# Masks inside the rotation products, small operations moved to GpSimd, split VectorE items and a new order in a two-layer attention kernel

## The chip, the cores and the metric

The kernel runs on one core of a Trainium2 chip. The metric is device time in microseconds. Before the change three runs took 602.8 us in the median (596.18 to 603.39). A core has five engines with an instruction queue each: TensorE (PE, matrix products), VectorE (DVE), ScalarE (ACT), GpSimd (POOL) and SyncE (SP, which here issues all transfers). They meet only through semaphores. An engine works through its queue in order, so an instruction that waits holds back all that stand behind it.

## The reference, cut to what matters

Sixteen sequences of 256 rows with 128 channels pass two layers. Layer 0 is a linear attention with a Taylor feature map over a context of 64 rows, joined with a windowed softmax attention (16 heads of 8, window 64); layer 1 is a cross attention to the same context (16 heads of 64) with rotary positions and a key mask, and a layer norm.

```python
# layer 0
q = xn @ Wq;  kv = encoder_out @ Wkv;  kv_win = xn @ Wwin       # xn = rmsnorm(x)
linear_out = (q_phi . kv_state) / (q_phi . k_state + EPS_DEN)    # phi: 1, x, x x^T / 2 of q @ Wqf, k @ Wkf
window_out = softmax(where(allowed, q k_win / sqrt(8), min)) @ v_win
x = x + concat([linear_out, window_out]) @ Wout
# layer 1
q, k, v = x @ Wq, ctx @ Wk, ctx @ Wv;  q = rope(q);  k = rope(k)
scores = where(mask, q k / 8, -1e9);  out = (softmax(scores) @ v) @ Wo
y = (x + out - mean) * rsqrt(var + 0.001) * gamma + beta
```

## The kernel before

The sixteen sequences ("batches") pass a pipeline of four stages, and step s works on stage L of batch s, A of batch s-1, B of batch s-2 and C of batch s-3. **L** loads a sequence and takes its RMS norm. **A** makes the projections of layer 0, splits them into three bf16 parts (`hi`, `mid`, `lo`) and lets SP write these to a scratch in DRAM and read them back in another layout (`qst`, `kst`, `qlin`, `klin`). **B** is the attention of layer 0 for two tiles of 128 rows (j = 0, 1). **C** is the attention of layer 1 for two tiles and the layer norm. **P** makes the keys and values of layer 1 for two batches at once, so it stands in even steps only; even and odd steps alternate from step 4 to step 15.

The work of a step is a list of items (`B.s0:1` is item s0 of stage B, tile 1). Each engine walks the same list and does its own part of every item; the list is written out by hand in `ORDERS` for each kind of step ("even", "odd", and steps 1, 2, 3, 16, 17). So the list alone sets the order on every engine. Items that need PSUM take the next of eight banks (`ring`), in the list's order: PE fills it and raises `ring_filled`, an engine drains it and raises `ring_drained`, and the item eight places later may fill the bank only then.

The names that matter:

- `B.s0` to `B.s3` scores of the window, of which DVE takes the maxima into `mx` (L990 of the profile); `B.m` transposes the maxima on PE (L629), ACT and DVE write them to `feat`, SP sends them into `qst` (L478), and `B.t0` to `B.t3` make the scores again, transposed and less the maximum (L634, L638).
- `B.o` on PE; `B.norm` on DVE takes the reciprocal (L999) and multiplies (`comb`, L1003); `B.cT` transposes `comb` (L670); `B.op` multiplies by Wout (L675), DVE adds the residual (`x1`, L1008); `B.xT` transposes that (L679), and DVE splits it into two parts `x1U` and `x1L` (L870, L1015), which the products `C.q0` to `C.q3` of the next step read.
- `C.q0` to `C.q3` queries of layer 1: ACT copies the rotated halves into `qs` (L851), DVE multiplies by the cosines into `qT` (L1023), GpSimd multiplies `qs` by the sines (L1133). For q0 and q2 DVE adds the two in the items `C.r0`, `C.r2` (L1039), for q1 and q3 GpSimd does (L1137).
- `C.s0`, `C.s1` scores (L702, L704), DVE's maximum and difference (L1044, L1051), ACT's exponential (L856), `C.n0`, `C.n1` DVE's sum and its reciprocal (L1058, L1061) and GpSimd's product (L1143), `C.p0`, `C.p1` transposes (L711), `C.y` values (L719) and then on DVE four operations that each need the one before: z, stats, mv, veps (L1065 to L1074). GpSimd raises `veps` to -1/2 and `C.fin` writes the output.
- `P.k0`, `P.k1` keys: DVE first multiplies the two rotation tables by the mask column `mcol` (L974, L975, into `coskm`, `sinkm`), then rotates (L896, L899); GpSimd adds the two products into `ka`.
- `K.m` the mask row (L984) and in `L.norm` the mean square `ms` (L914), both on DVE. GpSimd takes `ms` to the power -1/2 (L1119).

## Time and profile before

| What | Value |
|---|---|
| Median of 3 runs (range) | 602.8 us (596.18 to 603.39) |
| The profiled execution's own time | 598.1 us |
| Its span | 596.3 us |
| Granted TensorE clock, mean | 0.989 of full speed |
| PE busy | 536.6 us, 90% |
| DVE busy | 482.0 us, 81% |
| ACT busy | 406.5 us, 68% |
| POOL busy | 275.1 us, 46% |
| Share of the chain that ended last on PE, on DVE | 68%, 16% |
| DMA queue | 58.17 MB, 57.5% of 16 engines' span |

An engine's busy time is the union of its instructions' records. A matmul's end is modelled and lies past the start of the next one, so on PE lost time is read from the distances between starts: an idle time that a row shows in brackets is less than what was lost. "<-DVE x L1008" names what released the engine.

### The profile page before, as it was taken

What the parts mean: (1) busy time and instruction counts of PE and PEld (TensorE: products, weight loads), DVE (VectorE), ACT (ScalarE), POOL (GpSimd) and SP (SyncE); (2) the same over time, 40 slices, a digit from 0 to 9 for tenths busy, and PEclk for the clock granted to TensorE, in tenths of its full rate; (3) what the DMA queues carried; (4) which work ended last, traced back from release to release, by engine and by line L of the source; (5) the groups of instructions that cost most, each with busy time, mean ns of one, the idle gap of its engine ahead of it and who ended that gap; (6) DMA issues with size and microseconds to landing.
All of it is one profiled execution on the core that took longest, in us unless ns stands there. A gap on an engine that the chain in (4) does not pass through costs nothing.

```text
span 596.3 us, 17205 instructions
## 1 busy us (share of the span) xinstructions
PE 536.6 (90%) x6349; PEld 450.8 (76%) x6349; DVE 482.0 (81%) x1118; ACT 406.5 (68%) x953; POOL 275.1 (46%) x305
## 2 busy tenths in 40 slices
PE   2497999999999999999999999999999999998964
PEld 2375777787888878787888877887878878796854
DVE  6472777889698897889698897889698887978784
ACT  2355784968586885968586884968576884967531
POOL 2132335555364544555364544555463544546233
PEclk9999999999999999999999999999999999999978
DMA  6789464295917666295827656295916856390100
GB/s 204 148 110 141 99 105 74 84 112 141 123 51 113 115 121 78 83 111 140 121 56 112 116 119 80 83 111 135 133 48 95 133 115 94 95 114 19 27 4 15
DMA packets 151129, 59.27 MB, mean 99 GB/s; under 512 B 83334, under 2 KB 148614, under 8 KB 151046
## 3 DMA queue, kind: packets, MB, share of 16 engines
q1 hardware_dynamic: 151046, 58.17, 57.5%
q8 instruction: 52, 0.85, 0.7%
q14 instruction: 31, 0.25, 0.2%
HBM read 33.23 MB, written 16.25 MB: 83 GB/s over the span
## 4 chain that ended last, share of the span: by engine, by line
PE 68%; DVE 16%; issue 7%; ACT 4%; DMA 2%; SPq 1%; POOL 1%; DVEq 0%; POOLq 0%; ACTq 0%
PE ring L719 9%; PE ring L704 8%; PE ring L648 5%; PE ring L503 4%; PE ring L610 4%; PE ring L613 4%; PE ring L505 4%; PE ring L634 4%; PE ring L504 3%; PE ring L638 3%; DVE mx L990 3%; PE ring L711 3%; PE ring L656 2%; PE ring L702 2%; PE ring L670 2%
## 5 line engine op out<-in xcount | busy, mean ns | idle before, releaser
L1143 POOL TENSOR_TENSOR pex<-pex,rsum 128x512 f32<-128x512 f32 x64 | 66.6, 1051 | 134.8 <-DVE rsum L1061 134.5
L1133 POOL TENSOR_TENSOR qs<-qs,sinT 128x512 f32<-128x512 f32 x60 | 76.4, 1288 | 68.8 <-ACT qs L851 68.8
L851 ACT COPY qs<-ring 64x512 f32<-64x512 f32 x128 | 74.3, 581 | 40.1 <-PE ring L505 34.2
L990 DVE TENSOR_REDUCE mx<-ring 128x4 f32<-128x512 f32 x128 | 80.7, 673 | 0.3 <-PE ring L613 0.3
L827 ACT ACTIVATE pt<-ring 128x512 f32<-128x512 f32 x128 | 69.3, 594 | 4.0 <-PE ring L638 2.4
L704 PEld LDWEIGHTS ring<-kbd,qT 128*128 128x128 f32 x512 | 68.9, 196 | 2.3
L860 ACT COPY pT<-ring 128x512 f32<-128x512 f32 x64 | 36.9, 586 | 48.3 <-PE ring L711 48.1
L704 PE MATMUL ring<-kbd,qT 128*128 128x128 f32 x512 | 69.0, 279 | 0.0
L719 PE MATMUL ring<-vo,pT 128*128 128x128 f32 x512 | 63.8, 278 | 2.6 <-ACT pT L860 2.2
L719 PEld LDWEIGHTS ring<-vo,pT 128*128 128x128 f32 x512 | 59.7, 192 | 5.2 <-issue 4.4
L856 ACT ACTIVATE pex<-pex 128x512 f32<-128x512 f32 x64 | 39.7, 631 | 24.8 <-DVE pex L1051 24.8
L1044 DVE TENSOR_REDUCE mx<-ring 128x8 f32<-128x512 f32 x64 | 43.7, 682 | 11.5 <-PE ring L704 11.5
L638 PEld LDWEIGHTS ring<-qst,kst 114*128 114x128 bf16 x512 | 39.5, 97 | 15.8
L613 PEld LDWEIGHTS ring<-kst,qst 112*128 112x128 bf16 x512 | 39.5, 97 | 15.7
L1058 DVE TENSOR_REDUCE lsum<-pex 128x8 f32<-128x512 f32 x64 | 42.8, 669 | 9.7 <-ACT pex L856 9.7
L634 PE MATMUL ring<-ident_b,window 128*128 128x512 bf16 x128 | 48.8, 381 | 1.9 <-DMA qst<-feat 1.9
L638 PE MATMUL ring<-qst,kst 114*128 114x128 bf16 x512 | 49.6, 218 | 0.0
L613 PE MATMUL ring<-kst,qst 112*128 112x128 bf16 x512 | 49.5, 218 | 0.0
L610 PE MATMUL ring<-window,ident_b 128*128 128x512 bf16 x128 | 48.9, 382 | 0.7 <-DVE pex L1051 0.7
L1023 DVE TENSOR_TENSOR qT<-ring,cosT 128x512 f32<-128x512 f32 x64 | 42.9, 677 | 5.3 <-ACT qs L851 4.2
L1137 POOL TENSOR_TENSOR qT<-qT,qs 128x512 f32<-128x512 f32 x30 | 44.0, 1467 | 4.5 <-DVE qT L1023 0.4
L1051 DVE TENSOR_TENSOR pex<-ring,mx 128x512 f32<-128x512 f32 x64 | 44.0, 687 | 1.5
(162 smaller groups left out, 1364.4 us busy)
## 6 DMA issues: line engine op xcount, KB each, us to landing
vo<-vpair SPq DMA_DIRECT2D x32, 256.0 KB, 4.0
qst<-stack SPq DMA_DIRECT2D x32, 192.0 KB, 6.1
kst<-stack SPq DMA_DIRECT2D x16, 384.0 KB, 8.8
qlin<-stack SPq DMA_DIRECT2D x32, 192.0 KB, 6.2
...
```

The lines of the kernel that those rows point to most:

```text
L610: mm(r, ident_b[:, :], window[:, j, :, :].broadcast_to([128, 4, 128]), start=True, stop=False)
L613: last = mm(r[:, 128 * k:128 * k + 128], qst[p][0:KS, h, j, :, :].rearrange("r e t -> r (e t)"), kst[p][0:KS, h, 128 * j:128 * j + 128], s ...
L634: mm(r, window[:, j, 0, :], ident_b[:, :].rearrange("k (a t) -> k a t", a=1).broadcast_to([128, 4, 128]), start=True, stop=False)
L638: last = mm(r[:, 128 * k:128 * k + 128], kst[p][0:KT, h, 128 * j:128 * j + 128], qst[p][0:KT, h, j, :, :].rearrange("r e t -> r (e t)"), s ...
L704: last = mm(r[:, 128 * k:128 * k + 128], qT[:, 4 * i + k, 128 * j:128 * j + 128], kbd[p][:, 4 * i + k, :], start=False, stop=k == 3)
L719: last = mm(r[:, 0:128], pT[:, k // 4, k % 4, :], vo[p][:, k, :], start=k == 0, stop=k == PAIRS - 1)
L827: nc.scalar.activation(pt[:, j, 4 * g:4 * g + 4, :].rearrange("r h t -> r (h t)"), r, ACT.Exp, scale=float(HD0) ** -0.5).then_inc(ring_dra ...
L851: last = cp(qs[64 * e:64 * e + 64, n % 2, :], r[64 - 64 * e:128 - 64 * e, :])
L990: v.tensor_reduce(out=mx[:, j, 4 * g:4 * g + 4], in_=r.rearrange("t (h r) -> t h r", r=128), axis=AX.X, op=ALU.max).then_inc(ring_drained[ ...
L1051: v.tensor_tensor(out=pex[:, i, :].rearrange("t (h s) -> t h s", s=S), in0=ring[:, bank, :].rearrange("t (h s) -> t h s", s=S), in1=top, o ...
L1133: g.tensor_tensor(out=part, in0=part, in1=sin, op=ALU.mult).then_inc(c_qp, 1)
L1143: g.tensor_tensor(out=pex[:, i, :].rearrange("t (h s) -> t h s", s=S), in0=pex[:, i, :].rearrange("t (h s) -> t h s", s=S), in1=rs, op=ALU ...
```

## The change

It has four parts.

1. `coskm` and `sinkm` and their semaphore are gone. The rotation of the keys reads the plain tables and takes the mask column as a scalar: each of its three products becomes one `scalar_tensor_tensor`, (source x mask) x table. SP's reload of `mcol` then waits for GpSimd's sum of the keys (`k_kr`) where it waited for the masked tables (`k_cos`).
2. `ms` of `L.norm` and the mask row of `K.m` are made by GpSimd.
3. Dependent pairs on DVE are items of their own: `B.comb` behind `B.norm`, `B.xL` behind `B.xT`, `C.v0`, `C.v1` behind `C.n0`, `C.n1`, and `C.st`, `C.mv`, `C.ve` behind `C.y`.
4. Waits that another wait already implies are left out. Of instructions that only wait, the built program has 535 on PE (637 before), 130 on DVE (486), 118 on ACT (408), 82 on POOL (82) and 47 on SP (47).

All seven lists of `ORDERS` are written anew. No item's arithmetic changes otherwise, and the matmuls are the same 4539 in another order. Cut to its core:

```diff
     "even": items("""
-        A.xT:0 B.s0:0 B.s1:0 B.s2:0 B.s3:0 C.q0:0 C.q1:0 B.s0:1 C.r0:0 A.enc:0 B.s1:1 B.m:0 B.lin0:0
...
+        A.xT:0 B.s0:0 B.s1:0 B.s2:0 K.m:1 B.s3:0 C.q0:0 C.q1:0 P.v0:1 P.v1:1 B.lin0:0 B.s0:1 C.r0:0
+        A.enc:0 A.qk:0 A.rest:0 B.lin1:0 B.s1:1 B.m:0 A.load:0 B.s2:1 B.s3:1 B.lin2:0 B.lin3:0 C.q2:0 C.r2:0
...
     "odd": items("""
-        B.t2:1 B.t3:1 B.o:0 C.d0:1 A.w1:0 B.norm:0 C.p1:0 C.e0:1 C.s1:1 C.d1:1 C.n0:1 A.w2:0 B.cT:0
-        C.e1:1 B.pv:1 C.n1:1 C.y:0 B.o:1 B.norm:1 B.op:0 C.p0:1 C.p1:1 A.rd:0 C.fin:0 B.cT:1 L.xs:1
-        C.y:1 B.op:1 B.xT:0 A.vw:0 B.xT:1 C.fin:1"""),
...
+        A.xT:0 B.s0:0 B.s1:0 B.s2:0 C.q0:0 B.s3:0 C.q1:0 C.r0:0 B.s0:1 A.enc:0 A.qk:0 B.m:0 K.vo:1
+        A.rest:0 B.lin0:0 L.load:0 C.q2:0 B.s1:1 B.s2:1 A.w0:0 B.lin1:0 C.q3:0 A.emid:0 B.lin2:0 B.s3:1 B.lin3:0
+        A.mid:0 C.s0:0 K.m:1 B.t0:0 A.w1:0 C.r2:0 B.t1:0 C.d0:0 B.m:1 B.t2:0 B.t3:0 A.vw:0 C.e0:0
...
+        B.comb:1 C.y:0 C.st:0 C.p0:1 C.mv:0 B.cT:1 C.p1:1 B.xT:0 C.ve:0 B.xL:0 C.fin:0 L.xs:1 B.op:1
+        C.y:1 C.st:1 C.mv:1 C.ve:1 B.xT:1 B.xL:1 C.fin:1"""),
...
-                        wait(sp, k_cos, b.same(2, 0))
+                        wait(sp, k_kr, b.same(2, 0))
...
-                        for g in range(4):
-                            drained(pe, ring_drained, st, f"B.s{g}", j, own=bank)
+                        drained(pe, ring_drained, st, "B.s3", j, own=bank)
...
-                for n in range(4):
-                    drained(pe, ring_drained, st, f"B.t{n}", j, own=bank)
+                drained(pe, ring_drained, st, "B.t3", j, own=bank)
...
-                        for n in range(2):
-                            pe.wait_ge(c_qr[n], b.at(2, i + 1))
+                        if j == 0:
+                            for n in range(2):
+                                pe.wait_ge(c_qr[n], b.at(2, i + 1))
...
-                v.tensor_tensor(out=pairs(dst_a), in0=pairs(src), in1=cos.broadcast_to([128, 4, 2 * HD1]), op=ALU.mult)
+                v.scalar_tensor_tensor(out=pairs(dst_a), in0=pairs(src), scalar=mcol[:, :], in1=cos.broadcast_to([128, 4, 2 * HD1]),
+                                       op0=ALU.mult, op1=ALU.mult)
...
-                    if name == "L.norm":
-                        dve.wait_ge(a_ssq, b.at(2, 2))
-                        v.tensor_scalar(ms[:, :], ssq[:, :], 1.0 / D, 1e-6, ALU.mult, ALU.add).then_inc(a_ms, 1)
...
-                            v.tensor_scalar(coskm[:, :], cosk[:, :], mcol[:, :], None, ALU.mult).then_inc(k_cos, 1)
-                            v.tensor_scalar(sinkm[:, :], sink[:, :], mcol[:, :], None, ALU.mult).then_inc(k_cos, 1)
-                            dve.wait_ge(k_cos, b.same(2, 2))
...
-                        filled_before(dve, ring_filled, st, "B.cT", j)
+                    if name == "B.comb":
+                        bank, fill = st.ring("B.o", j)
...
+                    if name == "C.st":
+                        bank, fill = st.ring("C.y", j)
                         dve.wait_ge(c_z, b.tile(1, j, 1))
                         v.bn_stats(stats[:, :], z[:, :]).then_inc(ring_drained[bank], 1)
...
                     if name == "L.norm":
+                        pool.wait_ge(a_ssq, b.at(2, 2))
+                        g.tensor_scalar(ms[:, :], ssq[:, :], 1.0 / D, 1e-6, ALU.mult, ALU.add).then_inc(a_ms, 1)
...
+                    if name == "K.m":
+                        pool.wait_ge(in_m[p], b.same(32, 32))
+                        g.tensor_scalar(mrow[p][0:3, :], mrow_u[p][:, :], -1.0, big3[:, :], ALU.add, ALU.mult).then_inc(k_mrow, 1)
```

**PE, the last third of an odd step** (line numbers of the changed kernel are a few higher or lower: L670 is L672 there, L675 L677, L679 L681, L711 L713, L719 L721, L541 is A.vw). Before:

```order
L719 MATMUL ring<-vo,pT 128x128 x8
L662 MATMUL ring<-ident,lT 128x128 x2
L665 MATMUL ring<-ident,oT 128x128 x2
L675 MATMUL ring<-wout_s,combT 128x128 x2
L711 MATMUL ring<-ident,pex 128x128 x8
L670 MATMUL ring<-ident,comb 128x128 x2
L719 MATMUL ring<-vo,pT 128x128 x8
L675 MATMUL ring<-wout_s,combT 128x128 x2
L679 MATMUL ring<-ident,x 128x128
L541 MATMUL ring<-wwin_s,xnT 128x128 x2
L679 MATMUL ring<-ident,x 128x128
L526 MATMUL ring<-ident,xs 128x128 x2
```

With the change:

```order
L677 MATMUL ring<-wout_s,combT 128x128 x2
L664 MATMUL ring<-ident,lT 128x128 x2
L667 MATMUL ring<-ident,oT 128x128 x2
L721 MATMUL ring<-vo,pT 128x128 x8
L713 MATMUL ring<-ident,pex 128x128 x4
L672 MATMUL ring<-ident,comb 128x128 x2
L713 MATMUL ring<-ident,pex 128x128 x4
L681 MATMUL ring<-ident,x 128x128
L677 MATMUL ring<-wout_s,combT 128x128 x2
L721 MATMUL ring<-vo,pT 128x128 x8
L681 MATMUL ring<-ident,x 128x128
L531 MATMUL ring<-ident,xs 128x128 x2
```

The product by Wout of tile 1 (the second `wout_s` row) now stands ahead of the second group of eight `vo` products instead of behind it, so 8 matmuls lie between it and the transpose of `x`, where 2 (A.vw) and another transpose did. The eight `vo` products of tile 0, which stood ahead of `oT`, are now behind it, so they and four transposes of `pex` lie between `oT` and `comb`, where eight transposes did (and B.norm:1 and B.comb:1 of VectorE are ahead of its C.y:0, as the diff shows).

**DVE, the middle of an even step**, from the sums of the probabilities (`lsum`, `rsum`) on. Before:

```order
L1058 TENSOR_REDUCE lsum<-pex 128x8
L1061 RECIPROCAL rsum<-lsum 128x8
L1058 TENSOR_REDUCE lsum<-pex 128x8
L1061 RECIPROCAL rsum<-lsum 128x8
L974 TENSOR_SCALAR coskm<-cosk,mcol 128x128
L975 TENSOR_SCALAR sinkm<-sink,mcol 128x128
L896 TENSOR_TENSOR ka<-ring,coskm 128x512
L899 TENSOR_TENSOR kb<-ring,sinkm 128x4x64 x2
L914 TENSOR_SCALAR ms<-ssq 128x2
L1044 TENSOR_REDUCE mx<-ring 128x8
```

With the change (L894 and L898 are the rotation):

```order
L1042 TENSOR_TENSOR pex<-ring,mx 128x512
L894 SCALAR_TENSOR_TENSOR ka<-ring,mcol,cosk 128x512
L898 SCALAR_TENSOR_TENSOR kb<-ring,mcol,sink 128x4x64 x2
L951 TENSOR_TENSOR lo<-erest,mid 128x64
L1049 TENSOR_REDUCE lsum<-pex 128x8
L1055 RECIPROCAL rsum<-lsum 128x8
L1035 TENSOR_REDUCE mx<-ring 128x8
L1042 TENSOR_TENSOR pex<-ring,mx 128x512
L1049 TENSOR_REDUCE lsum<-pex 128x8
L1055 RECIPROCAL rsum<-lsum 128x8
L894 SCALAR_TENSOR_TENSOR ka<-ring,mcol,cosk 128x512
L898 SCALAR_TENSOR_TENSOR kb<-ring,mcol,sink 128x4x64 x2
```

The two table products are gone, and the rotation of the first key product comes ahead of the sums of tile 0, directly behind the difference that writes `pex`.

**SP, an even step**, with the numbers of the buffers. `stack1` is the scratch, `hi`, `mid`, `lo` its three writes, and the four reloads of `qst` and `kst` begin the item A.rd. Before:

```order
L395 DMA stack1_0<-hi 128x3x256
L395 DMA stack1_1<-hi 128x3x320
L478 DMA qst0<-feat 1x16x128 x2
L439 DMA xr1<-in_x 128x2x128
L442 DMA mcol<-in_mask_BxS2_bf1 64x1
L444 DMA mrow_u1<-in_mask_BxS2_bf1 3x64
L395 DMA stack1_0<-mid 128x2x256
L395 DMA stack1_1<-mid 128x2x320
L395 DMA stack1_0<-lo 128x256
L395 DMA stack1_1<-lo 128x320
L464 DMA qst1<-stack1_0 48x32x64
L466 DMA kst1<-stack1_1 48x16x192
```

With the change:

```order
L483 DMA qst0<-feat 1x16x128 x2
L400 DMA stack1_0<-hi 128x3x256
L400 DMA stack1_1<-hi 128x3x320
L400 DMA stack1_0<-lo 128x256
L400 DMA stack1_1<-lo 128x320
L400 DMA stack1_0<-mid 128x2x256
L400 DMA stack1_1<-mid 128x2x320
L438 DMA xa0<-in_x 128x2x128
L439 DMA ca0<-in_ctx_1024 64x128
L490 DMA vo0<-vpair 64x1024 x2
L469 DMA qst1<-stack1_0 48x32x64
L471 DMA kst1<-stack1_1 48x16x192
```

The third part (`lo`) is written ahead of the second, the load of the next sequence (`xa`, `ca`) stands behind the writes instead of ahead of them, the load of `xr` and the masks ahead of them, and two transfers of the values (`vo0`) stand between the writes and the reload.

## Rows read from the trace of the kernel before

**Rows 1.** The page, busy time by engine: us, share of the span, instructions.
```profile
PE 536.6 (90%) x6349; PEld 450.8 (76%) x6349; DVE 482.0 (81%) x1118; ACT 406.5 (68%) x953; POOL 275.1 (46%) x305
```
**Rows 2.** Chain that ended last, 221 to 288: start us, us, what.
```profile
221.00 0.89 PE ring L704 x8
...
288.11 0.89 PE ring L704 x8
```
**Rows 3.** Waits of TensorE, 97 to 530: us in total, times, longest.
```profile
PE ring L679 <- DVE x L1008: 4.2, 7, 1.0
PE ring L629 <- DVE mx L990: 3.4, 6, 0.6
PE ring L711 <- DVE kb L899: 3.0, 6, 0.7
PE ring L503 <- DVE feat L994: 2.4, 6, 0.4
PE ring L670 <- DVE comb L1003: 1.9, 6, 0.4
PE ring L702 <- issue: 1.5, 6, 0.3
```
**Rows 4.** Timeline of PE, end of an odd step: start us, us, [idle before].
```profile
226.03 1.05 PE L711 MATMUL ring<-ident,pex 128*128 128x128 f32 x8
227.38 0.41 PE L670 MATMUL ring<-ident,comb 128*128 128x128 f32 x2 [0.30 <-DVE comb L1003]
```
**Rows 5.** Timeline of DVE, the same place.
```profile
226.07 0.18 DVE L1072 BATCH_NORM_AGGREGATE mv<-stats 128x2 f32<-128x6 f32 x1
226.29 0.15 DVE L1074 TENSOR_SCALAR veps<-mv 128x1 f32<-128x1 f32 x1
226.36 0.35 DVE L999 RECIPROCAL rden<-ring 128x32 f32<-128x32 f32 x1
226.81 0.42 DVE L1003 TENSOR_TENSOR comb<-ring,rden 128x256 f32<-128x256 f32 x1
```
**Rows 6.** Timeline of all engines, the key product's rotation in an even step.
```profile
249.91 2.05 POOL L1143 TENSOR_TENSOR pex<-pex,rsum 128x512 f32<-128x512 f32 x2 [5.12 <-DVE rsum L1061]
...
250.54 0.50 DVE L974 TENSOR_SCALAR coskm<-cosk,mcol 128x128 f32<-128x128 f32 x1
...
250.96 1.08 DVE L975 TENSOR_SCALAR sinkm<-sink,mcol 128x128 f32<-128x128 f32 x1
...
253.48 0.66 PE L711 MATMUL ring<-ident,pex 128*128 128x128 f32 x4 [0.46 <-DVE kb L899]
```
**Rows 7.** Timeline of DVE, beginning of an odd step.
```profile
272.52 1.38 DVE L1039 TENSOR_TENSOR qT<-qT,qs 128x512 f32<-128x512 f32 x1
...
274.02 2.46 DVE L990 TENSOR_REDUCE mx<-ring 128x4 f32<-128x512 f32 x4
```
**Rows 8.** Groups by line and shape: count | busy us, mean ns | idle before.
```profile
L896 DVE TENSOR_TENSOR ka<-ring,coskm 128x512 f32<-128x512 f32 x16 | 11.0, 685 | 0.3
...
L1119 POOL TENSOR_TENSOR rstd<-ms,minus_half 128x2 f32<-128x2 f32 x16 | 11.3, 707 | 23.6 <-DVE ms L914 23.0
...
L984 DVE TENSOR_SCALAR mrow<-mrow_u,big 3x64 bf16<-3x64 uint8 x16 | 7.2, 448 | 0.0
...
L914 DVE TENSOR_SCALAR ms<-ssq 128x2 f32<-128x2 f32 x16 | 6.7, 422 | 9.8 <-ACT junk L744 9.8
```
**Rows 9.** Timeline of SP and PE: the last wide reload issued, the tile's first use.
```profile
255.54 2.95 SPq L468 DMA_DIRECT2D kst<-stack  x1
...
266.21 0.38 PE L610 MATMUL ring<-window,ident_b 128*128 128x512 bf16 x1
...
266.65 0.38 PE L610 MATMUL ring<-window,ident_b 128*128 128x512 bf16 x1
```
**Rows 10.** The page, DMA issues: KB each, median us from issue to landing.
```profile
kst<-stack SPq DMA_DIRECT2D x16, 384.0 KB, 8.8
```
**Rows 11.** Waits over the whole span, one of TensorE's.
```profile
PE ring L634 <- DMA qst<-feat: 1.9, 2, 1.4
```

More of the change, by code:

```diff
@@ L651, in emit @@
                     if name == "B.lpv":
-                        for i in range(4):
-                            drained(pe, ring_drained, st, f"B.lin{i}", j, own=bank)
+                        drained(pe, ring_drained, st, "B.lin3", j, own=bank)
                         for k in range(PAIRS):
@@ L979, in emit @@
                         one = "s (a d) -> s a d"
-                        rope(ka[:, i, :], kb[:, i, :], r, coskm[:, :].rearrange(one, a=1),
-                             sinkm[:, :].rearrange(one, a=1), ring_drained[bank])
-                    if name == "K.m":
-                        dve.wait_ge(in_m[p], b.same(32, 32))
-                        v.tensor_scalar(mrow[p][0:3, :], mrow_u[p][:, :], -1.0, big3[:, :], ALU.add, ALU.mult).then_inc(k_mrow, 1)
+                        rope(ka[:, i, :], kb[:, i, :], r, cosk[:, :].rearrange(one, a=1),
+                             sink[:, :].rearrange(one, a=1), ring_drained[bank])
                     if name in ("B.s0", "B.s1", "B.s2", "B.s3"):
```

132 lines of the change are left out of this document (67 added, 65 removed).

## The prediction, as made before the run

> **What bounds the kernel now.** I read the page first: PE is busy for 536.6 of 596.3 us [rows 1], so all other engines only matter where PE waits for them. The chain of waits gives the period: the same score product ends a pair of steps at 221.00 and at 288.11 [rows 2], 67.1 us for an even and an odd step, 33.55 a step. Then I read PE's waits in the steady part, 97 to 530 us, which is 433 / 67.1 = 6.45 pairs. Six groups carry it [rows 3]; their recorded idle time is 4.2 + 3.4 + 3.0 + 2.4 + 1.9 + 1.5 = 16.4 us in 37 waits, and all but the last name VectorE. The records hide a part. Eight fp32 products start 0.89 / 8 = 0.111 us apart [rows 2]; the eight transposes that start at 226.03 should be followed at 226.92, and the next starts at 227.38 [rows 4]. So 0.46 us was lost where the bracket says 0.30, and I add 0.16 us a wait: 16.4 + 37 x 0.16 = 22.3 us, 3.5 us a pair. This is all that a better order can give back in the steady part; the rest of 67.1 us is products and their own issue.
>
> **Why VectorE is late.** Three places. At the end of an odd step `comb` (226.81) comes behind the chain that the layer norm makes out of C.y [rows 5], and PE stands at the transpose of `comb`; one transpose later it stands at `x` for the same reason (the group L679). In an even step the two table products take 0.50 and 1.08 us, and PE waits for `kb` [rows 6]. At the beginning of an odd step VectorE works without a gap (1.38 us for C.r0, 2.46 for four maxima [rows 7]) and PE waits for B.m, A.qk and the C.s1 group (L629, L503, L702).
>
> **What the change removes, step by step.**
>
> *Work taken from VectorE.* A pair holds one `coskm` and one `sinkm`, 0.50 + 1.08 us [rows 6], two mask rows of 0.448 and two `ms` of 0.422 [rows 8]: 3.3 us of VectorE a pair. Where the small operations are long, another engine is the cause: `sinkm` is as wide as `coskm`, starts at 250.96 and ends at 252.04, just after GpSimd's two products that run from 249.91 to 251.96 [rows 6]. So one of the two engines stood still for the other. SBUF — State Buffer in the Trainium skill, "Who interferes with whom", says that VectorE and GpSimd share one port pair and that whichever comes first keeps it for its whole instruction; by that rule, and the row agrees, the saving is in the removed waits more than in the arithmetic.
>
> *The rotation as scalar_tensor_tensor.* No row shows this form. The nearest is the same product without the scalar, 0.685 us [rows 8]; the far end is a product of equal size that met GpSimd, 1.38 us [rows 7]. I take 0.685, since the source still lies in PSUM and only one wide operand in SBUF. At the far end an even step gains 2 x 0.7 and about 2 x 0.4 for the halves, 2.2 us of VectorE, about what it lost.
>
> *Dependent pairs.* `veps` ends at 226.44, but the independent reciprocal starts at 226.36, 0.08 before. `mv` ends at 226.25 and `veps`, which needs it, starts at 226.29, 0.04 after [rows 5]. So a neighbour that needs the one before costs 0.12 us more. By the lists of instructions 269 such neighbours fall to 196, and 73 x 0.12 = 8.8 us of VectorE, 0.55 a step. VectorE: DVE Perf Modes in the Trainium skill, "The DRAIN you can't avoid", says that chaining without semaphores saves nothing; by it this term would be 0. The row speaks against that here, and I keep 8.8.
>
> *Fewer waits.* An instruction that only waits costs nothing where the engine is behind. In a dependent chain it costs some: `comb` starts 0.10 us after its reciprocal ends (226.71 to 226.81), `veps` 0.04 after `mv` [rows 5], 0.06 us each. On PE one group is put down to issue, 1.5 us [rows 3]. I take nothing by itself; what it brings is in the walk below.
>
> *GpSimd.* It gets 32 small operations. The nearest row is its own small power, 0.707 us [rows 8], the other end is nothing; at most 23 us beside 275.1 busy [rows 1]. It is covered by 54% idle time. If that cover goes, the norm or C.p0 waits, and 0.7 us a step is the price.
>
> **The sum for a pair.** PE's losses by cause, each recorded time plus 0.16 a wait [rows 3]: `comb` 2.9, `x` 5.3, `kb` 4.0, and the odd step's beginning 4.4 + 3.4 + 2.5 = 10.3 us in 6.45 pairs.
> - `comb`: the list now has B.norm:1 and B.comb:1 ahead of C.y:0, and VectorE does them while PE is at the values' eight products. 2.9 goes.
> - `x`: B.op:1 stands ahead of the last C.y, so its addition has eight products to hide behind. 5.3 goes.
> - `kb`: the tables are gone, and 1.6 us less stands ahead of PE's transposes. 4.0 goes.
> - Beginning of the odd step: I walked both queues with 0.61 us for each 512-wide operation of VectorE (2.46 / 4 [rows 7]), and on PE 0.44 for a B.s (266.21 to 266.65 [rows 9]) and about 0.70 for the six products of a C.q at the 0.111 above and a little more. VectorE comes to A.xT about 1.25 us into the step, takes 1.4 for its six operations, and the maxima of s0, s1, s2 and s3 with C.q0 between end at 5.65; PE has A.xT, five B.s, two C.q, A.enc and A.qk ahead of B.m, 5.4 us; the eighth at 11.4 against 11.5; then C.s1 finds C.r2 0.3 us late, because GpSimd is in its own sum. That is 0.7 us a pair, 4.5 us, where 10.3 was: 5.8 goes.
> - Beginning of the even step: the last tile's C.st, C.mv, C.ve, B.xL and C.fin now stand ahead of A.xT, and P.v0, P.v1 are moved far forward. The same walk has PE waiting 0.3 us for A.enc's bank and 0.4 for A.qk's, 0.7 us a pair that was not there: 4.5 us back.
>
> Together 2.9 + 5.3 + 4.0 + 5.8 - 4.5 = 13.5 us.
>
> **Ends.** In step 2 three quarters of the two waits for `qst<-feat`, 1.9 us [rows 11], go, as P.k0, P.k1 and B.lpv now stand between B.m and B.t0; bounds -4 to +3 for the first 97 us. The last 67 us are a chain through VectorE, ScalarE and GpSimd, which keeps its links; bounds -4 to +4, taken as 0. Sum: 13.5 + 2 = 15.5 us.
>
> The profiled execution took 598.1 us, so 582.6. The median of the runs shown is 602.8, 0.8% above it; on that scale the forecast is **587 us**.
>
> **Rivals.**
>
> *A: VectorE is late again elsewhere.* My walk supposes no collision with GpSimd except C.r2. C.r0 met one (1.38 instead of about 0.67 us [rows 7]) and will meet it again, since GpSimd starts the next sine product at that moment; each unforeseen one costs up to 0.7 us. Two more a pair take 9 us from the gain: 594 to 599, in the middle 596. For it: 81% busy and VectorE as releaser of nearly all waits. Chance 0.27.
>
> *B: more than I count.* Both beginnings run free and the last steps shorten: 22.3 + 4 + 2, 574 to 578. Chance 0.09.
>
> *C: the reload of the stacks becomes the bound (slower).* The last wide reload is issued at 255.54, takes 8.8 us to land [rows 9, 10], 264.3, and PE first uses the tile at 266.21 [rows 9]: 1.9 us of room, and steps that are shorter by 1 us take half of it. In the new order SP writes `lo` ahead of `mid` and has the next sequence's load and two value transfers between the writes and the reload of even steps. It holds the reload back only if `lo`, which needs VectorE, or the eight P items come late. From about 2 us later on each even step is lengthened by what is over; 5 us later is +3 x 6.45 = 19 us against the 15.5: 606. Against it: the list has A.lo, P.v2 and P.v3 well ahead of where they were. Chance 0.09, about half of it beyond 2%.
>
> *D: nothing of weight changes*, because scalar_tensor_tensor costs its far end or the new lists lose in one place what they gain in another: 600 to 606. Chance 0.07.
>
> Forecast itself, 582 to 592: 0.48.
>
> **Numbers.** 2% of 602.8 is 12 us, about what a measurement of this kernel can tell from no change; so faster is below 590.7. Of my own case's 0.48 some 0.38 lies there, and all of B: 0.47, and I put 0.01 for A's lower end: 0.48. Slower: half of C and a third of D, 0.07. Same: 0.45. The range goes from B's low end, 574, to the end of A, 600; C, most of D and some of A's upper end are left out, less than 0.2.
>
> **What would show it.** Right: a pair of steps at about 65 us; the groups of `comb`, `x` and `kb` gone from PE's waits; `sinkm` gone and the rotation at 0.68 and 0.41 us; PE's idle time at the beginnings of steps short and for `mx`, `rest` or `erest`. Wrong: PE waits at B.s0 for a DMA (C), a rotation above 1 us (D), `qT` or `mx` as releasers with more than 10 us in all (A), or a pair still at 67 us.

## The result, and the profile after

The changed kernel took 609.0 us in the median of four runs (607.57 to 610.92), the kernel before 602.2 (596.18 to 603.39). The ratio is 1.014, with a 95% interval of 1.009 to 1.019: 1.4% slower, where 587 us was forecast. The profiled execution took 608.9 us with a span of 607.1. All medians and ratios here are of executions in the fast state; only h1_new_odd had others, four of its ten (601.4, 602.2, 603.2 and 1330.4 us), and they are left out.

The page of the changed kernel: busy time by engine, the granted clock in 40 slices, and the shares of the chain that ended last.

```profile
PE 544.8 (90%) x6349; PEld 455.3 (75%) x6349; DVE 472.7 (78%) x1070; ACT 405.5 (67%) x953; POOL 282.7 (47%) x337
...
PEclk9779999999999999999999989999999999999976
...
PE 34%; DVE 27%; DMA 10%; issue 10%; SPq 9%; ACT 5%; POOL 3%; DVEq 0%; POOLq 0%; ACTq 0%
```

VectorE has 9.3 us less to do than in [rows 1], as intended. But the chain, which was PE's for 68% before, is PE's for 34% now, and 19% of it is transfers and the queue that issues them. TensorE's waits between 97 and 530 us say where (us in total, times, longest):

```profile
PE ring L638 <- DMA qst<-feat: 10.0, 6, 2.3
PE ring L615 <- DMA kst<-stack: 3.1, 5, 0.8
PE ring L677 <- ACT combT L840: 1.7, 6, 0.3
PE ring L704 <- issue: 1.4, 5, 0.3
PE ring L508 <- DVE rest L927: 1.0, 5, 0.2
PE ring L628 <- DVE mx L978: 0.8, 4, 0.2
```

Beside [rows 3] nearly everything that was to go has gone: no row for `comb` or `kb`, none for `x` in this stretch. In its place stands a wait of 10.0 us that no term of the forecast has: `qst<-feat`, the transfer of the maxima, once in each of the six odd steps. In five of them PE stands at B.t0:1; in step 13 it stands at B.t0:0 (1.5 us), since there the transfer for tile 0 took 3.5 us to land. Here is the chain of waits through one of them (start us, us, what):

```profile
208.39 0.68 DVE mx L978
209.19 0.20 DVE feat L982
209.41 0.57 SPq L483
...
210.66 0.59 SPq L490
...
212.60 1.31 SPq L439
213.95 0.59 SPq L400
...
215.11 1.55 SPq L400
...
217.55 0.55 SPq L483
218.16 1.70 DMA qst<-feat
219.99 0.38 PE ring L638
```

SP first waits for the maxima of tile 0 (209.41), then issues two transfers of the values (L490), the load (L439) and both parts of `hi` and `mid` (L400), each 0.5 to 1.6 us of its queue. Only at 217.55 does it come to the maxima of tile 1. When were they ready? VectorE's and TensorE's timelines of the same stretch:

```profile
213.12 0.27 PE L633 MATMUL ring<-ident,mx 128*16 128x128 f32 x1
215.48 0.27 DVE L982 TENSOR_TENSOR feat<-ring,feat 16x128 bf16<-16x128 f32 x1
219.99 0.38 PE L638 MATMUL ring<-ident_b,window 128*128 128x512 bf16 x1 [1.78 <-DMA qst<-feat]
```

They were written at 215.75, so they lay 1.8 us in front of a busy queue, and PE, which was there at 218.0 (219.99 less 1.99 lost from start to start), would have met them late, if only just, even if SP had been free: from the first of the two issues to PE's start it took 217.55 to 219.99, 2.4 us (0.6 until the second is issued, 1.7 until that has landed, 0.1 more), and 2.25 us is all there is. In the kernel before the same three events read:

```profile
211.24 0.27 DVE L994 TENSOR_TENSOR feat<-ring,feat 16x128 bf16<-16x128 f32 x1
...
211.54 1.25 SPq L478 DMA_DIRECT2D qst<-feat  x2
...
215.25 0.38 PE L634 MATMUL ring<-ident_b,window 128*128 128x512 bf16 x1
```

SP took the transfer at once, and PE came 3.7 us later.

**Where the 10.8 us of span went.** A step is taken from its first A.xT transpose on PE to the next one's. Until step 4 begins the changed kernel gains 2.2 us (97.23 before, 95.03 now); the twelve steps 4 to 15 take 414.0 us instead of 403.3, 10.7 more; from step 16 to the end it is 98.1 instead of 95.8, 2.3 more. The end goes with the granted clock: in the last 18.1 us it is 0.71 of full speed in the changed kernel and 0.91 in the one before, and e2 below, with the same last lists and 0.92, takes 96.0 us. The forecast had -2, -13.5 and 0 (the 13.5 over the 6.45 pairs from 97 to 530 us; the six pairs counted here are 12.6 of it). The six pairs of steps now last 69.6, 68.8, 67.1, 71.4, 67.6 and 69.4 us, where each was 67.1 to 67.4. From start to start PE loses 14.6 us to the two transfers in them, 11.2 at `qst<-feat` and 3.4 at `kst<-stack`. Less these, a typical pair is 66.46 us: 0.65 below before, where 2.1 was forecast.

### The profile page after: what moved, and what is told of

Same layout as the page of the kernel before. It is cut to its first block, busy times and chain, and to the rows that moved or that the text cites. A ratio compares the mean times of both kernels' runs of the same rounds, so it can differ in the third digit from the quotient of the medians.

```text
span 607.1 us, 16441 instructions
## 1 busy us (share of the span) xinstructions
PE 544.8 (90%) x6349; PEld 455.3 (75%) x6349; DVE 472.7 (78%) x1070; ACT 405.5 (67%) x953; POOL 282.7 (47%) x337
## 4 chain that ended last, share of the span: by engine, by line
PE 34%; DVE 27%; DMA 10%; issue 10%; SPq 9%; ACT 5%; POOL 3%; DVEq 0%; POOLq 0%; ACTq 0%
DVE mx L978 7%; PE ring L721 7%; DMA kst<-stack 6%; DVE qT L1031 4%; PE ring L706 3%; DMA qst<-feat 3%; PE ring L713 3%; DVE qT L1015 3%; PE ring L651 3%; PE ring L677 2%; SPq L400 2%; PE ring L638 2%; ACT qs L849 2%; PE ring L642 2%; DVE pex L1042 2%
## 5 line engine op out<-in xcount | busy, mean ns | idle before, releaser
L1144 POOL TENSOR_TENSOR pex<-pex,rsum 128x512 f32<-128x512 f32 x64 | 66.2, 1048 | 101.2 <-DVE rsum L1055 101.2
L1134 POOL TENSOR_TENSOR qs<-qs,sinT 128x512 f32<-128x512 f32 x60 | 76.6, 1293 | 66.0 <-ACT qs L849 65.9
L706 PE MATMUL ring<-kbd,qT 128*128 128x128 f32 x512 | 68.3, 277 | 0.0
L721 PE MATMUL ring<-vo,pT 128*128 128x128 f32 x512 | 66.1, 284 | 0.8 <-ACT pT L858 0.8
L721 PEld LDWEIGHTS ring<-vo,pT 128*128 128x128 f32 x512 | 62.1, 198 | 2.5 <-issue 2.5
L1035 DVE TENSOR_REDUCE mx<-ring 128x8 f32<-128x512 f32 x64 | 43.3, 676 | 10.7 <-PE ring L706 9.7
L1031 DVE TENSOR_TENSOR qT<-qT,qs 128x512 f32<-128x512 f32 x32 | 42.7, 1334 | 4.5 <-POOL qs L1134 4.4
L1138 POOL TENSOR_TENSOR qT<-qT,qs 128x512 f32<-128x512 f32 x30 | 40.3, 1342 | 11.6 <-DVE qT L1015 8.9
```

The source lines that it names most:

```text
L706: last = mm(r[:, 128 * k:128 * k + 128], qT[:, 4 * i + k, 128 * j:128 * j + 128], kbd[p][:, 4 * i + k, :], start=False, stop=k == 3)
L721: last = mm(r[:, 0:128], pT[:, k // 4, k % 4, :], vo[p][:, k, :], start=k == 0, stop=k == PAIRS - 1)
L1031: v.tensor_tensor(out=qT[:, 2 * n:2 * n + 2, :], in0=qT[:, 2 * n:2 * n + 2, :], in1=part, op=ALU.add).then_inc(c_qr[0], 1)
L1134: g.tensor_tensor(out=part, in0=part, in1=sin, op=ALU.mult).then_inc(c_qp, 1)
L1144: g.tensor_tensor(out=pex[:, i, :].rearrange("t (h s) -> t h s", s=S), in0=pex[:, i, :].rearrange("t (h s) -> t h s", s=S), in1=rs, op=ALU ...
```

## The experiments

Eighteen kernels ran. Ratios are to the kernel before, with 95% intervals; "pair" is the mean of the six pairs of steps in the profiled execution, "less DMA" the typical pair after PE's losses at transfers are taken off (from start to start; a figure worked out from the trace, good to about 0.1 us). "All new code" stands for parts 1, 2 and 4 and the split items.

| Kernel | What it is | Ratio (95%) | Pair | Less DMA |
|---|---|---|---|---|
| after | the change | 1.014 (1.009 to 1.019) | 69.0 | 66.5 |
| e9 | before + masks | 0.989 (0.986 to 0.992) | 66.5 | 66.4 |
| e10 | before + GpSimd | 0.998 (0.995 to 1.001) | 67.1 | 67.1 |
| e8 | before + fewer waits | 0.994 (0.992 to 0.997) | 66.9 | 66.9 |
| e1 | all new code, old lists | 0.988 (0.984 to 0.991) | 66.2 | 66.2 |
| e4 | after, masks undone | 1.016 (1.011 to 1.022) | 69.5 | 66.8 |
| e2 | after, maxima ahead of `mid` | 1.005 (1.003 to 1.008) | 68.3 | 66.3 |
| e3 | after, SP's order mended | 1.006 (1.002 to 1.010) | 68.0 | 65.5 to 66.5 |
| e5 | after, B.m:1 earlier | 1.001 (0.999 to 1.004) | 67.5 | 66.5 |
| e6 | after, no maxima transfers | 0.992 (0.989 to 0.996) | 67.3 | 66.6 |
| e11 | e1 with B.m:1 late | 1.036 (1.032 to 1.040) | 71.7 | 68.3 |
| h1 | e1 + new odd list | 0.995 (0.990 to 1.000) | 67.2 | 64.2 to 65.5, once 67.1 |
| h2 | e1 + new even list | 1.013 (1.008 to 1.019) | 68.9 | 68.1 |
| h3 | e1 + new lists 16, 17 | 0.988 (0.982 to 0.993) | 66.2 | 66.2 |
| e7 | e1 + new lists 1 to 3 | 0.984 (0.981 to 0.988) | 66.5 | 66.2 |
| e12 | e7, end of odd list rewritten | 0.987 (0.984 to 0.990) | 66.7 | 66.6 |
| b2 | e7 + new odd list, B.m:1 early | **0.983 (0.979 to 0.987)** | 66.0 | 64.2 to 65.9 |
| b1 | b2 + B.s3:1 earlier | 0.990 (0.985 to 0.994) | 66.6 | 66.4 |
| b3 | b1 + B.m:0 later in even | 0.990 (0.984 to 0.995) | 66.7 | 66.5 |

### The code without the lists

e1_old_lists: the changed code with the lists of before; each split item stands directly behind what it was part of.

```diff
-        C.y:1 C.st:1 C.mv:1 C.ve:1 B.xT:1 B.xL:1 C.fin:1"""),
+        C.y:1 C.st:1 C.mv:1 C.ve:1 B.op:1 B.xT:0 B.xL:0 A.vw:0 B.xT:1 B.xL:1 C.fin:1"""),
```

> The changed code (masks in the products, GpSimd's two operations, fewer waits, split items) with the seven lists of the kernel before; each split item stands directly behind the one it was part of. Theory Q (the new lists' place for SP's transfers is what cost the time, the code itself helps): PE's wait for kb goes, worth 4 us, and the fewer waits are worth up to 2 us; 596 to 600 us, ratio to before 0.990 to 0.997, and no wait of PE for qst<-feat in the steady part. Rival V (the code itself costs: scalar_tensor_tensor is longer, GpSimd's small operations come late): 602 to 608 us, ratio 1.000 to 1.010, with the norm or C.p0 waiting for POOL.

It took 594.8 us, below the expected range, and all six pairs are at 66.2 us. The new code makes the kernel 1.2% faster; so the new lists took back 2.6%. Its waits of TensorE, 97 to 530 us, have no `kb` and no `comb`:

```profile
PE ring L633 <- DVE mx L978: 3.4, 6, 0.6
PE ring L681 <- DVE x L999: 3.4, 7, 1.0
PE ring L721 <- ACT pT L858: 2.3, 6, 0.4
PE ring L508 <- DVE feat L982: 1.9, 6, 0.3
```

The three parts were then put one at a time into the kernel before.

e9_masks_only:

```diff
-                            v.tensor_scalar(coskm[:, :], cosk[:, :], mcol[:, :], None, ALU.mult).then_inc(k_cos, 1)
-                            v.tensor_scalar(sinkm[:, :], sink[:, :], mcol[:, :], None, ALU.mult).then_inc(k_cos, 1)
...
-                v.tensor_tensor(out=pairs(dst_a), in0=pairs(src), in1=cos..., op=ALU.mult)
+                v.scalar_tensor_tensor(out=pairs(dst_a), in0=pairs(src), scalar=mcol[:, :], in1=cos..., op0=ALU.mult, op1=ALU.mult)
```

> The kernel before with the first part of the change alone: the mask column inside the rotation's products, coskm and sinkm gone. Theory Q: PE's wait for kb, 0.62 us from start to start in each even step, goes: 4 us, 597 to 600 us, ratio 0.991 to 0.996. Rival V (scalar_tensor_tensor loses what the tables gave): 601 to 604 us, ratio 0.998 to 1.003.

595.3 us, a little below the expected range. The pair is 0.7 us shorter and PE's wait for `kb` is gone, 0.62 to 0.67 us a pair in most pairs before; six pairs are 4.1 us. The medians differ by 6.5 us, the two profiled executions by 3.6 in span, so the rest of the 6.5 is in no trace.

e10_gpsimd_only:

```diff
                     if name == "K.m":
-                        dve.wait_ge(in_m[p], b.same(32, 32))
-                        v.tensor_scalar(mrow[p][0:3, :], mrow_u[p][:, :], -1.0, big3[:, :], ALU.add, ALU.mult)...
+                        pool.wait_ge(in_m[p], b.same(32, 32))
+                        g.tensor_scalar(mrow[p][0:3, :], mrow_u[p][:, :], -1.0, big3[:, :], ALU.add, ALU.mult)...
```

> The kernel before with the second part alone: ms of L.norm and the mask row of K.m on GpSimd. Theory Q: VectorE's 0.87 us a step lie where PE does not wait for it: 600 to 603 us, ratio 0.997 to 1.002. Rival V (VectorE's whole load counts): 596 to 599 us, ratio 0.990 to 0.995.

600.3 us, an interval with 1 in it. e8_waits_only:

```diff
-                        for n in range(4):
-                            drained(pe, ring_drained, st, f"B.t{n}", j, own=bank)
+                        drained(pe, ring_drained, st, "B.t3", j, own=bank)
```

> The kernel before with the fourth part of the change alone: the waits that another wait implies are left out. Theory Q: worth little, since VectorE and PE mostly had arrived late at them: 598 to 602 us, ratio 0.993 to 1.000. Rival W (the fewer waits carry most of the 7 us that the new code gains on the old lists, by shorter dependent chains and shorter issue on PE): 594 to 597 us, ratio 0.986 to 0.992, with all of PE's gaps named issue shorter.

598.8 us: 0.6% and 0.2 us a pair. The three single parts take 0.70, 0.06 and 0.22 us from a typical pair, e1 takes 0.93: in the steady pairs the code gains what its parts gain. In kernel time this does not show: the parts' medians gain 1.1%, 0.2% and 0.6%, e1 1.2%. (In e1's profile step 2 lasts 38.5 us, in that of before 36.0, with the same list for both.) The same masks taken out of the changed kernel, e4_masks_back (the diff of e9 the other way round):

> The changed kernel with the first part undone: DVE makes coskm and sinkm at the beginning of P.k0 again and the rotation is three plain products. Theory Q: DVE has more to do in even steps only, where PE hardly waits for it in the changed kernel, and the odd steps bound by SP are as they are: 608 to 613 us, ratio 1.010 to 1.020. Rival V (DVE's load in even steps sets the pace): 613 to 618 us, ratio 1.020 to 1.028, with PE waiting for kb or B.m longer.

612.4 us, within the expected range. TensorE waits for `kb` again, now at B.t, and the ratio rises by 0.2%, less than the intervals can tell.

```profile
PE ring L639 <- DVE kb L898: 1.5, 6, 0.2
```

### The maxima of tile 1

e2_feat_before_mid and e3_sp_order leave every engine's program as it is but SP's.

```diff
     "odd":   (e2)
-        A.mid:0 C.s0:0 K.m:1 B.t0:0 A.w1:0 C.r2:0 B.t1:0 C.d0:0 B.m:1 B.t2:0
+        A.mid:0 C.s0:0 K.m:1 B.t0:0 C.r2:0 B.t1:0 C.d0:0 B.m:1 A.w1:0 B.t2:0
     "odd":   (e3)
-        A.enc:0 A.qk:0 B.m:0 K.vo:1 ...  A.elo:0 A.lo:0 A.w2:0
+        A.enc:0 A.qk:0 A.w0:0 B.m:0 ...  A.elo:0 A.lo:0 A.w2:0 K.vo:1
     "even":  (e3)  A.w0:0 ahead of B.m:0, A.w1:0 ahead of B.m:1, L.load:0 behind it, K.vo:1 behind A.w2:0
```

> The changed kernel; in the list of odd steps A.w1:0 (SP writes mid) stands behind B.m:1 (SP sends the maxima of tile 1), nothing else moves on any engine but SP. Theory Q: the transfer qst<-feat of tile 1 is issued about 1.8 us earlier (when DVE has written feat), and PE's wait at B.t0:1 of about 2 us in each of six odd steps goes: 11 us, of which up to 1 us a step may come back because mid, lo and so the reload of kst come 0 to 1 us later; 598 to 603 us, ratio 0.992 to 1.000. Rival V (VectorE is the bound and PE would wait there anyway): 606 to 610 us, ratio 1.006 to 1.014, PE waits at B.t0:1 for ring banks or for DVE instead.

> The changed kernel with SP-only items moved in the even and odd lists: A.w0 ahead of B.m:0 in both, in even steps A.w1 and L.load around B.m:1 and K.vo behind A.w2 (as they were relative to the reload), in odd steps K.vo behind A.w2. Other engines' programs are unchanged. Theory Q: hi is written 4 to 6 us earlier, the feat transfer of tile 1 goes out when it is ready, and the reload lands 1 to 2 us earlier: 11 us of waits for qst<-feat and 3.5 us for kst<-stack go, 594 to 598 us, ratio 0.985 to 0.993. Rival V: 604 to 609 us, ratio 1.003 to 1.012.

Both gained 0.8% to 0.9%, less than expected (e2 604.4 us for 598 to 603, e3 605.4 for 594 to 598), and stayed slower than before. In e2 the maxima go out as soon as they are written (SP's timeline), and PE still waits (TensorE's, the same step):

```profile
215.47 1.19 SPq L483 DMA_DIRECT2D qst<-feat  x2
...
218.69 0.38 PE L638 MATMUL ring<-ident_b,window 128*128 128x512 bf16 x1 [0.78 <-DMA qst<-feat]
```

The maxima were written at 215.44 and PE was there at 217.7, 2.3 us later; two issues take 0.6 us up to the second, and a landing, counted from the issue, takes 1.5 us at best, 1.7 in the median and up to 3.4. e3 got the maxima wait down to 4.8 us, and in even steps the reload came 3 to 4 us earlier, as supposed. In odd steps it did not: there the value transfers, now ahead of it, take 1.1 to 2.3 us of SP, it lands 1 to 3 us after the next step has begun, and the wait at B.s0 doubled.

```profile
PE ring L615 <- DMA kst<-stack: 6.3, 6, 2.2
PE ring L638 <- DMA qst<-feat: 4.8, 4, 1.7
```

Numerically e3 is in rival V's range, but no wait for VectorE has grown; V is not what it shows.

e5_maxima_early moves the item on all engines, e6_no_maxima_dma leaves the transfers out.

```diff
     "odd":   (e5)
-        K.m:1 B.t0:0 A.w1:0 C.r2:0 B.t1:0 C.d0:0 B.m:1 B.t2:0 B.t3:0
+        K.m:1 B.t0:0 B.m:1 A.w1:0 C.r2:0 B.t1:0 C.d0:0 B.t2:0 B.t3:0
     (e6)
-                        for i in range(2):
-                            sp.dma_start(qst[p][KS + i:KS + i + 1, ...], mT[:, j, i, :]).then_inc(b_shift[j], 16)
...
-                            pe.wait_ge(b_shift[j], b.at(32, 32))
```

> The changed kernel; in the list of odd steps B.m:1 stands directly behind B.t0:0 instead of behind C.d0:0, so on every engine its parts come ahead of C.r2, C.d0 and B.t1:0, and on SP behind A.w1 (mid) as before. Theory Q (the new odd list leaves too little between the maxima of tile 1 and B.t0:1, where PE meets their transfer): PE waits about 0.6 us at B.m:1 for the maximum of B.s3:1, feat is written about 1.8 us earlier, and the 2 us at B.t0:1 go; net 1.0 to 1.5 us a pair, 601 to 604 us, ratio 0.999 to 1.006. Rival L (the latency of the reload and of the queue moves with it; what is won at B.t0:1 is lost at the next step's B.s0): PE's waits for kst<-stack grow by as much, 607 to 610 us. Rival V (VectorE's order is what binds): 609 to 613 us because C.r2 and C.d0 come later.

(In e5's list B.m:1 stands between B.t0:0 and A.w1, so SP issues the maxima ahead of `mid`, and not behind it as its expectation says.)

> The changed kernel with SP's transfers of the maxima into qst and PE's wait for them left out (so the maxima are not subtracted); everything else is as in the changed kernel. It prices the whole effect of these transfers. Theory Q: the 11 us of waits go and the reload comes at most 1 us earlier in each step: 594 to 599 us, ratio 0.986 to 0.995, and a pair of steps at 66.5 us or a little more, still not below the 66.2 us of the old lists with the new code. Rival V: 604 to 609 us.

e5 took 602.1 us, 1.3% better than the changed kernel; the waits of TensorE are now

```profile
PE ring L638 <- DMA qst<-feat: 3.1, 4, 1.2
PE ring L633 <- DVE mx L978: 2.3, 5, 0.5
PE ring L615 <- DMA kst<-stack: 2.2, 5, 0.7
```

e6 took 595.7 us. So the maxima's transfers cost the changed kernel 2.2%, about 13 us; a part of it may be the reload, for which PE waits 2.5 us in six pairs, from start to start, where it was 3.4. And without them its list is still not better than the old one with the same code (0.988): 66.6 against 66.2 us a pair.

e11_transplant puts the suspected fault into the old odd list:

```diff
-        C.q3:0 B.lin2:0 B.m:1 B.lin3:0 ... C.n0:0 C.v0:0 B.lpv:0 C.s1:0 C.d1:0 A.load:0 B.t0:1
+        C.q3:0 B.lin2:0 B.lin3:0 ... C.n0:0 C.v0:0 B.lpv:0 B.m:1 C.s1:0 C.d1:0 A.load:0 B.t0:1
```

> The kernel of e1_old_lists with one item moved: in the old list of odd steps B.m:1 stands directly behind B.lpv:0, so that only C.s1:0 (1.4 us of PE) lies between the maxima of tile 1 and B.t0:1 on PE, where some 5 us did. It puts the suspected fault of the new list into the old one. Theory Q: PE waits 2 to 2.5 us for qst<-feat in each of six odd steps, 12 to 15 us: 606 to 611 us, ratio 1.006 to 1.015, pairs at 68.2 to 68.8 us. Rival (the wait has another cause in the new list, such as the number of transfers ahead on SP): 595 to 599 us, ratio 0.988 to 0.995.

```profile
PE ring L638 <- DMA qst<-feat: 19.4, 6, 3.2
```

624.5 us, twice the expected loss. The cause is the one named, since one moved item makes the wait; its size I had too low. A pair is 5.5 us longer than e1's: 3.4 us from start to start at the transfer, and 2.1 us more. The 2.1 are TensorE's clock. In the 5 us from the end of each of the six waits it is granted 0.50 or 0.66 of full speed (e1: 1.00 in all its pairs); here the first of them (us, busy of PE, PEld, DVE, ACT, POOL, granted clock, DMA share, GB/s):

```profile
151.00:156.00 5.00, 4.86 (x79) 3.91 (x80) 0.89 (x2) 2.71 (x9) 1.49 (x3) 0.50 0.43 118
```

The same 64 products, in e11 behind the wait and in the changed kernel at full speed:

```profile
152.93 1.94 PE L651 MATMUL ring<-pt,vw 128*32 128x64 f32 x64
217.14 1.08 PE L651 MATMUL ring<-pt,vw 128*32 128x64 f32 x64
```

Three pairs have half speed for 5 us, the other three 0.66 for 5 us, which is as much as half speed for 3.4: 2.5 and 1.7 us of work are lost, 2.1 in the mean (an estimate from the clock's rows).

### Which list

> The kernel of e1_old_lists (0.988 of before) with the new list of odd steps only. Theory Q: nearly the whole loss is here; PE waits about 2 us for qst<-feat in each of six odd steps, and part of it for the reload: 604 to 610 us, ratio 1.003 to 1.014. Rival E (the loss comes from both lists together, since an odd step starts with what an even one leaves): 596 to 602 us, ratio 0.990 to 1.000.

> The kernel of e1_old_lists with the new list of even steps only. Theory Q: no wait for qst<-feat, some for the reload at most, and the even list's own new stalls (erest, rest, pt, oT: 1.2 us a pair) against nothing removed but what the masks removed already: 594 to 600 us, ratio 0.988 to 0.998. Rival E: 601 to 606 us, ratio 0.999 to 1.007, with PE at kst<-stack or feat.

> The kernel of e1_old_lists with the new lists of steps 16 and 17 only. The trace of the changed kernel has 98.1 us from the beginning of step 16 to the end, that of before 95.8. Theory Q: they cost about 2 us: 595 to 598 us, ratio 0.989 to 0.994. Rival (the difference was one execution's chance, or was handed over from the steps before): 592 to 595 us, ratio 0.984 to 0.989.

Each edit is one list of `ORDERS` taken over whole from the change. This is where my theory, too, fell in part. h1, with the new odd list, took 599.6 us: slower than e1 by 0.7% only, though it has the maxima wait. h2, with the new even list, took 609.7, above both ranges: 2.5% slower than e1, as much as all new lists together. h3 is e1 again: with the old lists ahead of them the new last lists cost nothing. TensorE's waits in h1, then in h2:

```profile
PE ring L638 <- DMA qst<-feat: 8.9, 6, 2.2
PE ring L633 <- DVE mx L978: 3.6, 4, 0.9
```

```profile
PE ring L615 <- DMA kst<-stack: 3.7, 5, 1.1
...
PE ring L651 <- ACT pt L825: 0.8, 5, 0.2
```

Less its transfers, an h1 pair is at 64.2 us in two cases and 65.5 in three (in these, and in the last, PE waits 1.06 us at B.m:0 of the even step for `mx`); the last one is at 67.1, because behind its wait of 1.9 us the granted clock is 0.66 for 5 us. The forecast's terms for the odd list, `comb`, `x` and its beginning, are 14.0 us in 6.45 pairs, which would put a pair at 64.0: two pairs come near it, the others gain 0.7 of 2.2. And what the list gains it loses at B.t0:1. An h2 pair is 1.85 us above e1's without any transfer. What PE waits for there by name is small (`pt` 0.32, `oT` 0.27, `qT` 0.14 us a pair from start to start); its gaps named issue grow by 0.8. Some 0.3 to 0.4 stays without a name, and why the gaps grow is open; the clock is not it, as it is 1.00 in all six pairs. The reload waits add 0.75.

Beside the new odd list the new even list is dear as well, if less so. e5 above and b2 below have the same code, the same start and the same odd list with B.m:1 early, and differ in the even list and the last two: 602.1 against 589.6 us, 67.5 against 66.0 us a pair, 66.5 against 65.3 in the mean without transfers. So it costs 1.2 us a pair there, and 0.3 more in waits for transfers.

### A version that beats both

e7_new_start (new lists 1, 2, 3 in e1) and e12_best:

```diff
     "odd":   (e12)
-        C.y:0 C.st:0 C.mv:0 C.ve:0 B.o:1 B.norm:1 B.comb:1 B.op:0 C.p0:1 C.p1:1 A.rd:0 C.fin:0 B.cT:1 L.xs:1
-        C.y:1 C.st:1 C.mv:1 C.ve:1 B.op:1 B.xT:0 B.xL:0 A.vw:0 B.xT:1 B.xL:1 C.fin:1
+        C.y:0 C.st:0 B.o:1 B.norm:1 C.mv:0 B.comb:1 C.ve:0 B.op:0 C.p0:1 B.cT:1 C.p1:1 A.rd:0 C.fin:0 L.xs:1
+        B.xT:0 B.xL:0 B.op:1 C.y:1 C.st:1 C.mv:1 C.ve:1 A.vw:0 B.xT:1 B.xL:1 C.fin:1
```

> The changed code with the old lists for even and odd steps, 16 and 17, and the new lists for steps 1, 2 and 3. Theory Q: the new start lists are worth what the trace shows, 95.0 against 99.7 us at the beginning of step 4: 588 to 592 us, ratio 0.977 to 0.984. Rival: the difference at the start is chance of one execution (clock, DMA latency): 593 to 597 us, ratio 0.984 to 0.992.

> A version meant to beat both: the changed code, the new lists for steps 1 to 3, the old ones for the rest, with the end of the odd list written so that B.comb:1 comes ahead of C.ve:0, B.cT:1 between C.p0:1 and C.p1:1, and B.op:1 ahead of C.y:1. Theory Q: PE's wait for x (0.57 us a pair) and the wait for pT (0.54) go, up to 0.4 comes at combT: 4 to 7 us less than e7_new_start's ratio of 0.984: 585 to 589 us, ratio 0.972 to 0.979. Rival: the waits go to the next item, as they did in the new lists: 590 to 594 us, ratio 0.981 to 0.988.

e7 took 592.2 us, at the edge of its range: step 3 lasts 31.6 us with the new list against 34.2 in e1. e12 removed the waits for `x` and `pT`, and paid with 0.36 at `comb` and 1.1 at B.m:0 and `erest` in the next even step; its rival held.

> The changed code; new lists for steps 1 to 3 and odd steps, old ones for even steps, 16 and 17; in the odd list B.m:1 directly behind B.t0:0 and A.w1:0 behind it. Theory M (the place of B.m:1 is the one fault of the new odd list): PE's wait for qst<-feat of 1.7 us a pair falls to 0 to 0.4, and 1.0 appears at B.m:1: pairs at 65.6 to 66.2 us, 587 to 592 us, ratio 0.975 to 0.984. Rival (mended in one place, the wait goes to the next: the reload or B.m:0 of the even step): 593 to 599 us, ratio 0.985 to 0.995.

> As b2_mended_odd, with B.s3:1 ahead of C.q3:0 in the odd list, so that its maximum is ready when PE comes to B.m:1. Theory M: the wait of 1.0 at B.m:1 falls to 0.4, pairs at 65.0 to 65.6 us, 584 to 589 us, ratio 0.969 to 0.979. Rival: VectorE has no slack there, C.q3 comes later by what B.s3 comes earlier: as b2_mended_odd within 2 us.

> As b1_mended_more, with B.m:0 behind B.lin0:0 and B.s2:1 in the even list, where PE waited 1.06 us for the maxima in four of six even steps of h1_new_odd. Theory M: that wait goes, up to 1.0 us a pair: 579 to 585 us, ratio 0.962 to 0.972. Rival: PE waits the same time at A.qk or B.s3:1 for a bank of the ring, because VectorE is behind by as much: as b1_mended_more within 2 us.

The edits are e5's in b2; `B.s3:1` from behind `B.lin2:0` to ahead of `C.q3:0` in b1; `B.m:0` from behind `B.s1:1` to behind `B.s2:1` in the even list in b3. b2 took 589.6 us, 1.7% faster than before and 3% faster than the change. The maxima wait has shrunk to 1.3 us:

```profile
PE ring L633 <- DVE mx L978: 6.3, 10, 0.9
PE ring L615 <- DMA kst<-stack: 2.7, 3, 1.1
...
PE ring L638 <- DMA qst<-feat: 1.3, 3, 0.7
```

b2's lead over e7 (0.983 against 0.984) is within the intervals, so that the mended odd list beats the old one is not shown. b1 and b3 missed their ranges (593.7 and 593.0 us): with C.q3 behind B.s3:1 TensorE waits at C.s0 for `qT` instead,

```profile
PE ring L704 <- DVE qT L1031: 5.0, 6, 0.8
```

which is more than the 0.6 a pair won at B.m:1.

## Why the prediction was wrong

The forecast was wrong in sign. Its own time of 582.6 us misses 608.9 by 26.3: 24.2 in steps 4 to 15, 2.3 at the end, and nothing at the start.

- **Bound and room: nothing speaks against them.** PE set the time before (68% of the chain), from start to start its waits come to 3.7 us a pair where 3.5 was worked out, and no pair of any run is shorter than 65.8 us.
- **Masks: right.** `kb` 4.0 us; e9 shows 4.1 in the six pairs. The rotation took the near end plus a little, 0.73 and 0.47 us for 0.685 and 0.41 taken; the far end of 1.38 is excluded (groups of the changed kernel: count | busy us, mean ns | idle before).

```profile
L898 DVE SCALAR_TENSOR_TENSOR kb<-ring,mcol,sink 128x256 f32<-128x256 f32 x32 | 13.8, 474 | 0.0
L894 DVE SCALAR_TENSOR_TENSOR ka<-ring,mcol,cosk 128x512 f32<-128x512 f32 x16 | 11.6, 725 | 0.5 <-PE ring L510 0.5
...
L1120 POOL TENSOR_SCALAR mrow<-mrow_u,big 3x64 bf16<-3x64 uint8 x16 | 9.3, 581 | 0.9 <-DMA mrow_u<-in_mask_BxS_bf 0.9
...
L1114 POOL TENSOR_SCALAR ms<-ssq 128x2 f32<-128x2 f32 x16 | 3.1, 191 | 49.1 <-ACT junk L746 48.5
```

- **GpSimd: right.** The two operations take 0.58 and 0.19 us, below the bound of 0.707, and cost nothing (e10).
- **Fewer waits: a little low.** Nothing by itself was taken; e8 has 0.6%.
- **Dependent pairs: not shown.** 8.8 us of VectorE was worked out. e1, where the pairs stand together, gains what the other three parts gain; no run separates the new neighbours from the rest of the lists.
- **`comb` and `x`: the waits went as worked out,** but a wait of 0.44 us a pair for `combT` (ScalarE, between B.cT:1 and B.op:1) came into their place, which the step did not have.
- **"Beginning of the odd step": right as far as it went.** Its two places and the C.s1 group lost 1.9 us a pair before and lose 0.8 now.
- **The new even list: the first failed step, "Beginning of the even step" and no term behind it.** The walk had 0.3 us for A.enc's bank and 0.4 for A.qk's; the trace has 0.28 (`erest`) and 0.36 (`rest`). But it ended there. Behind it the new even list has `pt`, `oT` and longer gaps of issue, and the list costs 1.85 us a pair without transfers beside the old odd list (h2) and 1.2 beside the new one (b2 against e5), where 0.7 was taken: 3 to 7 us in all. Which of its moves does it is not shown.
- **The steady sum: the second failed step, and the larger.** It had no term for a transfer. I walked PE and VectorE through the list, but not the leg that goes from B.m:1 through ScalarE, VectorE, SP and 1.7 us of landing to B.t0:1, although the text of the change shows SP's queue, and although the prediction itself takes this very wait from [rows 11] for the start. That is 11.2 us (e2, e5, e6, e11), with 3.4 at the reload. Behind one of the six waits (the one that ends at 356.8) the clock fell too, about 1.1 us more.
- **The ends.** The start's -2 came as -2.2, but by luck: three quarters of 1.9 is 1.4 and not 2, and though the wait for `qst<-feat` went, step 2 became 0.4 us longer (36.0 to 36.4), and step 3 gave 2.8 (34.4 to 31.6), of which the working says nothing. The last steps' 2.3 us go with a lower clock (0.71 against 0.91 in the last 18.1 us), not with the last lists (h3, and e2 with 96.0 us).

**The rivals.** C was of the right kind, transfers take over as the bound, and its 606 us is with D's upper end the nearest of all the numbers; but it had 0.09, and it looked at the reload, where 3.4 of 14.6 us lie. Its argument against, that `lo` is well ahead in the list, was about another transfer. A (VectorE late again elsewhere) is seen on VectorE itself. The additions of `qT` are the same instructions in both kernels; the changed one, then e1:

```profile
L1031 DVE TENSOR_TENSOR qT<-qT,qs 128x512 f32<-128x512 f32 x32 | 42.7, 1334 | 4.5 <-POOL qs L1134 4.4
```

```profile
L1031 DVE TENSOR_TENSOR qT<-qT,qs 128x512 f32<-128x512 f32 x32 | 27.6, 864 | 0.0
```

Additions that meet no product of GpSimd take 0.67 to 0.69 us in both kernels. In e1 17.9 of the 27.6 us lie beside such a product, with the new lists 33.4 of the 42.7: 15 us more of VectorE. By its page e1's VectorE is busy for 463.5 us, 18.5 less than in [rows 1]; half of that relief was lost to the order. SBUF — State Buffer in the Trainium skill, "Who interferes with whom", says that an operation of VectorE with two inputs in SBUF contends with one of GpSimd that reads SBUF; the trace agrees, and the maxima (one input, in PSUM) stay at 0.675 us. How much of this reached TensorE no run separates.

Of what was asked for under "what would show it", signs of both kinds came: the three groups are gone, and a pair is at 67 us and more with PE waiting for a DMA.
